# Decoder layer, expert stage: moments of h ahead of the low half of W2, four buffers for gathered rows, TensorE's program written out

## The chip, the cores and the metric

The program runs on one core of one Trainium2 chip. The metric is the device time of one execution in microseconds (us); the lower, the better. The engines are called by their names: TensorE (PE in the rows; PEld is its weight load), VectorE (DVE), ScalarE (ACT), GpSimd (POOL) and SyncE (SP). SP and POOL issue the stage's DMAs.

## The reference

A decoder layer in float32 on x of shape (8, 224, 512): self-attention, cross-attention over a context of 750 rows, and a mixture of experts, each with a residual and a layernorm. The change is in the experts:

```python
probs = softmax(x_flat @ Wr + br); topk_w, topk_idx = top_k(probs, 2)      # 16 experts, 1792 tokens
h = einsum('nc,ech->neh', x_flat, W1) + b1
h = layernorm(h, g1, be1)                                                  # over 512 values
h = gelu(h, approximate=False)
expert_out = einsum('neh,eho->neo', h, W2) + b2
y_flat = sum(take_along_axis(expert_out, topk_idx) * topk_w)
```

## The kernel before

The stages run one after the other: `self_attention`, `cross_attention` twice, `output_router`, `experts` (with `routing` at its head) and `combine`. `routing` sorts the 3584 pairs of token and expert into tiles of 128 slots that each have one expert; there are N = 43 tiles, of which the last ones may hold no token. `experts` works through them so that even and odd positions come from the two halves of the list (`tile`): each of the two weight buffers then sees its expert change only when its half moves on to the next one. A load of W1 (2048 KB, already split into a high and a low part) or of W2 (1024 KB) whose expert is that of the buffer is skipped by a condition (`wait_changed`).

A product of two float32 matrices is three passes in a reduced format (`matmul3`): high by high, high by low, low by high. So each operand is split: ScalarE rounds the high part, VectorE subtracts to get the low part. For tile i the work is:

- GpSimd gathers 128 rows of x by an indirect DMA into `x` (two buffers, 256 KB);
- TensorE transposes them (line 1982), ScalarE makes `xT_hi` (L1891), VectorE `xT_lo` (L1943);
- TensorE makes h in a PSUM bank: one matmul for the bias (L1968) and twelve (L89 to L91);
- VectorE takes the moments of h with `bn_stats` (L1951) and `bn_aggr` (L1956); GpSimd makes the inverse root and the shift (L82, L84, L1872, "the root" below);
- ScalarE writes `normed` (L1894) and TensorE transposes it (L1998), ScalarE takes the gelu (L1909) and `g_hi` (L1913), VectorE `g_lo` (L1959);
- ScalarE makes `w2_hi` (L1905) and VectorE `w2_lo` (L1947), each over 128x2048 values, for every tile, whether W2 was loaded anew or not (in the rows these are `ex_w_hi` and `ex_w_lo`);
- TensorE makes y in another bank (13 matmuls), ScalarE copies it out (L1900), GpSimd scatters it (L1857).

The order of work on each engine is written by hand, in a `body(u, p)` for position i = 2u + p. TensorE: transposes of x(i+1), h(i), transposes of normed(i-1), y(i-2). ScalarE: `xT_hi`(i+1), `normed`(i-1), copy of y(i-3), `w2_hi`(i-1), gelu and `g_hi` of i-1. VectorE: `xT_lo`(i+1), `w2_lo`(i-1), moments of h(i), `g_lo`(i-1), with two small comparisons (L1933) between. SP: W1 of i+1 once h(i-1) is done, then gamma and beta and W2 of i-1. GpSimd: gather(i+2), scatter(i-3), root(i), so the gather of x(i+2) comes behind root(i-1), and each root waits for whatever DMAs stand before it. Each scatter waits until the one before it has landed.

`steps` runs bodies -1 to 5 written out, 6 to 41 in a hardware loop of 18 turns of two bodies, and the rest written out again; GpSimd's program is written out in full in any case.

## Time and profile before

| | |
|---|---|
| median of 3 runs | 2699.83 us (2694.93 to 2700.45) |
| profiled execution, its own time | 2691.08 us |
| span of its profile | 2689.5 us |
| experts, first transpose of x to last scatter issued | 2223.2 to 2621.3 us of the span |
| TensorE busy in the whole span | 2329.4 us (87%) |
| VectorE, ScalarE, GpSimd busy | 1472.1, 1055.0, 704.4 us |
| mean granted TensorE clock | 0.942 of 2.4 GHz |

The span is what lies between the first and the last instruction of the profiled execution; the rest of its own time lies around it. The stage of the experts is 398 us of it. In the table "busy" of TensorE counts modelled ends of pipelined matmuls, so the starts of its instructions say more than their durations. A row of the timeline gives start, duration, engine, line, operation, output and inputs, shapes, count, and in brackets how long the engine was idle before it and what ended that.

### The profile page before, as it was taken

How to read it: one execution, taken by the hardware profiler on the slowest of the kernel's cores; microseconds unless marked ns; L12 is line 12 of the kernel's file. 1: busy time of each engine (PE TensorE's matmuls, PEld its weight loads, DVE VectorE, ACT ScalarE, POOL GpSimd, SP SyncE). 2: the span in 40 equal slices, each digit the busy share in tenths (PEclk: the TensorE clock that was granted, in tenths of full speed). 3: DMA queues.
4: the chain of work that ended last, by engine and by line, in shares of the span. 5: the costliest groups of instructions: out<-in, count | busy, mean ns of one | idle time of the engine just before them, and what ended most of it. 6: DMA issues, size and time to landing. Idle time of an engine off the chain costs nothing. (4 is left out here: it accounts for less than half of the span.)

```text
span 2689.5 us, 40452 instructions
## 1 busy us (share of the span) xinstructions
PE 2329.4 (87%) x13671; PEld 2077.3 (77%) x13671; DVE 1472.1 (55%) x2802; ACT 1055.0 (39%) x1975; POOL 704.4 (26%) x749
## 2 busy tenths in 40 slices
PE   6999599999999999959999999999996947888870
PEld 5999588989988989848898898998995735666660
DVE  4444346547547547454564654754755865555545
ACT  2111124435435335333452443543533105665651
POOL 4666412212112113131221221211211313333330
PEclk9999799999999999969999999999998968998995
DMA  6777522021021121021201202102103425656327
GB/s 232 256 252 241 201 80 66 1 66 33 33 66 25 41 66 25 7 104 60 67 20 46 63 3 66 32 35 66 25 8 121 124 105 199 238 189 222 110 94 223
DMA packets 116579, 263.13 MB, mean 98 GB/s; under 512 B 15124, under 2 KB 56196, under 8 KB 114340
## 3 DMA queue, kind: packets, MB, share of 16 engines
q1 hardware_dynamic: 96052, 189.05, 22.0%
q0 software_dynamic: 20192, 72.89, 7.9%
q8 instruction: 34, 0.56, 0.1%
q10 hardware_dynamic: 272, 0.39, 0.0%
q14 instruction: 29, 0.24, 0.0%
HBM read 273.17 MB, written 70.91 MB: 128 GB/s over the span
## 5 line engine op out<-in xcount | busy, mean ns | idle before, releaser
L836 POOL TENSOR_SCALAR xa_probs<-xa_probs,xa_stat 112x752 f32<-112x752 f32 x256 | 227.9, 894 | 1207.3 <-DVE xa_stat L1022 1207.3
L89 PE MATMUL xa_ring<-xa_ctx_hi,xa_wk_hi 128*128 128x376 f32 x1024 | 349.9, 342 | 66.2 <-POOL xa_ctx_lo L824 49.0
L90 PE MATMUL xa_ring<-xa_ctx_lo,xa_wk_hi 128*128 128x376 f32 x1024 | 346.8, 339 | 0.0
L91 PE MATMUL xa_ring<-xa_ctx_hi,xa_wk_lo 128*128 128x376 f32 x1024 | 345.9, 338 | 0.0
L981 DVE TENSOR_TENSOR xa_v<-xa_ring,xa_v 128x512 fp32r<-128x512 f32 x96 | 66.4, 692 | 451.9 <-ACT xa_v L873 443.3
L89 PE MATMUL xa_ring<-xa_wv_hi,xa_ctx_hi 128*128 128x512 f32 (+1 forms) x768 | 306.4, 399 | 4.4 <-DVE xa_k L989 3.4
L898 ACT ACTIVATE xa_probs<-xa_scores,xa_stat 112x752 f32<-112x752 f32 x256 | 227.4, 889 | 205.6 <-DVE xa_stat L1012 199.1
L90 PE MATMUL xa_ring<-xa_wv_lo,xa_ctx_hi 128*128 128x512 f32 (+1 forms) x768 | 302.9, 394 | 0.0
L91 PE MATMUL xa_ring<-xa_wv_hi,xa_ctx_lo 128*128 128x512 f32 (+1 forms) x768 | 302.4, 394 | 0.0
L89 PEld LDWEIGHTS xa_ring<-xa_ctx_hi,xa_wk_hi 128*128 128x128 f32 x1024 | 196.9, 192 | 74.3 <-issue 49.4
L873 ACT CAST xa_v<-xa_ring 128x512 fp32r<-128x512 f32 x96 | 56.3, 587 | 497.9 <-PE xa_ring L91 408.3
L1009 DVE TENSOR_REDUCE xa_stat<-xa_scores 112x1 f32<-112x752 f32 x256 | 238.6, 932 | 0.5
L997 DVE TENSOR_TENSOR xa_pT_lo<-xa_ring,xa_pT_hi 128x448 fp32r<-128x448 f32 x384 | 216.6, 619 | 16.7 <-ACT xa_pT_hi L886 13.0
L1142 PE MATMUL xa_ring<-xa_pT_hi,xa_v 128*128 128x224 f32 (+1 forms) x768 | 187.7, 284 | 41.8 <-DVE xa_pT_lo L997 36.2
L989 DVE TENSOR_TENSOR xa_k<-xa_ring,xa_k 64x376 fp32r<-64x376 f32 (+1 forms) x256 | 140.0, 547 | 146.7 <-ACT xa_k L880 145.0
L880 ACT CAST xa_k<-xa_ring 64x376 fp32r<-64x376 f32 (+1 forms) x256 | 119.9, 468 | 203.1 <-PE xa_ring L91 189.6
L90 PEld LDWEIGHTS xa_ring<-xa_ctx_lo,xa_wk_hi 128*128 128x128 f32 x1024 | 196.7, 192 | 0.0
L91 PEld LDWEIGHTS xa_ring<-xa_ctx_hi,xa_wk_lo 128*128 128x128 f32 x1024 | 196.3, 192 | 0.0
L1142 PEld LDWEIGHTS xa_ring<-xa_pT_hi,xa_v 128*128 128x128 f32 (+1 forms) x768 | 151.7, 197 | 53.7 <-DVE xa_pT_lo L997 46.5
L1142 PE MATMUL xa_ring<-xa_pT_lo,xa_v 128*128 128x224 f32 (+1 forms) x768 | 186.0, 283 | 0.0
L1119 PE MATMUL xa_scores<-xa_k,xa_q_hi 128*112 128x376 f32 x512 | 177.2, 346 | 9.8 <-DVE xa_k L989 9.8
L886 ACT CAST xa_pT_hi<-xa_ring 128x448 fp32r<-128x448 f32 x384 | 181.3, 539 | 8.4 <-PE xa_ring L1130 3.2
(271 smaller groups left out, 5209.3 us busy)
## 6 DMA issues: line engine op xcount, KB each, us to landing
ex_w<-w_split_scratch SPq DMA_DIRECT2D x43, 2048.0 KB
xa_raw<-in_ctxT_dram SPq DMA_DIRECT2D x62, 750.0 KB, 6.0
ex_w_raw<-in_L_ffn_W_dram SPq DMA_DIRECT2D x43, 1024.0 KB
w_split_scratch<-sa_e_split POOLq DMA_DIRECT2D x32, 1024.0 KB, 5.3
sa_e_raw<-in_L_ffn_W_dram POOLq DMA_DIRECT2D x32, 512.0 KB, 6.9
xa_q_raw<-qT_scratch SPq DMA_DIRECT2D x32, 448.0 KB, 6.5
qT_scratch<-sa_xq SPq DMA_DIRECT2D x8, 896.0 KB, 5.5
oT_scratch<-xa_oT SPq DMA_DIRECT2D x16, 448.0 KB, 3.1
```

The lines of the kernel that those rows point to most:

```text
L89: pe.matmul(out, stat_hi, mov_hi, start=first, stop=False)
L90: pe.matmul(out, stat_hi, mov_lo, start=False, stop=False)
L91: return pe.matmul(out, stat_lo, mov_hi, start=False, stop=last)
L836: pool.tensor_scalar(probs[:, h % 2, j, 0:KW], probs[:, h % 2, j, 0:KW], stat[:, h, j, 3:4], 1.0, ALU.mult, ALU.mult).then_inc(probs_ready, 1)
L880: act.copy(k[0:DH, (2 * pair + i) % 4, n * HALF:n * HALF + width], bank("keys", pair, n)[i * DH:(i + 1) * DH, 0:width]).then_inc(key_first, 1)
L886: act.copy(pT_hi[:, 2 * n:2 * n + 2, :].rearrange("p t s -> p (t s)"), bank("transposes", h, n)[:, 0:2 * S]).then_inc(ring_first, 1)
L898: act.activation(probs[:, h % 2, j, 0:KW].rearrange("p (i s) -> p i s", i=2), s_bank[j][0:QT, :, 0:HALF], ACT.Exp, bias=stat[:, h, j, 1:2] ...
L989: ins = dve.tensor_tensor(k[(slice(DH, 128), *part)], bank("keys", pair, n)[i * DH:(i + 1) * DH, 0:width], as_f32(k[(slice(0, DH), *part)] ...
L997: dve.tensor_tensor(pT_lo[part].rearrange("p t s -> p (t s)"), bank("transposes", h, n)[:, 0:2 * S], as_f32(pT_hi[part]).rearrange("p t s ...
L1009: dve.tensor_reduce(stat[:, h, j, 0:1], s_bank[j][0:QT, :, 0:HALF], mybir.AxisListType.XY, ALU.max)\
L1119: last = pe.matmul(s_bank[j][0:QT, i, 0:HALF], q[:, h, j * QT:(j + 1) * QT], k[:, h % 4, i * HALF:(i + 1) * HALF], start=(n == 0), stop=(n ...
L1142: last = pe.matmul(bank("product", h)[:, 0:S], v[0:rows, t, h].rearrange("p i d -> p (i d)"), p[0:rows, t, :], start=(t == 0 and n == 0), ...
```

## The change

Four edits, all in `experts`:

- VectorE's `w2_lo`(i-1), with its wait for `w2_hi`, moves from before the moments of h(i) to behind them (before `g_lo`(i-1)). In its old place stands the comparison for y's bias, with a wait of its own for y(i-3). A wait for VectorE's own `bn_aggr` of the tile before stands ahead of `bn_stats`.
- Gathered rows have four buffers with a semaphore each (`AHEAD = 4`). Four gathers are issued at the start, gather(i+3) in position i, and it stands behind scatter(i-3), not ahead of it.
- TensorE's transposes read buffer (i+1) mod 4.
- TensorE's bodies -1 to 44 are written out one by one; the hardware loop is gone for TensorE alone. This also lets the buffer number be a constant.

```diff
-        x = two("x", [128, D])
+        AHEAD = 4
+        x = [m.sb(f"x{n}", [128, D]) for n in range(AHEAD)]
...
             def gather(i):
                 pool.wait_ge(codes_ready, 2)
-                if i >= 2:
-                    pool.wait_ge(xT_full, i - 1)
+                if i >= AHEAD:
+                    pool.wait_ge(xT_full, i - AHEAD + 1)
...
-            gather(0)
-            gather(1)
+            for i in range(AHEAD):
+                gather(i)
             for i in range(N + 3):
-                if i + 2 < N:
-                    gather(i + 2)
                 if i >= 3:
                     scatter(i - 3)
+                if i and i + AHEAD - 1 < N:
+                    gather(i + AHEAD - 1)
                 if i < N:
                     pool.wait_ge(mv_ready, i + 1)
...
                 if real(j):
-                    dve.wait_ge(w2_hi_done, j + 1)
-                    dve.tensor_tensor(w2_lo[q][:], w2_raw[q][:], as_f32(w2_hi[q][:]), ALU.subtract).then_inc(w2_done, 1)
+                    if not known_below(j, 2):
+                        dve.wait_ge(y_full, j - 1)
                     pick(tile(u, p, -1), pick2[q][:], pick2_done)
                 if real(i):
                     dve.wait_ge(h_full, i + 1)
+                    if not known_below(i, 1):
+                        dve.wait_ge(mv_ready, i)
                     dve.bn_stats(bn[:], h_bank[p][:, :]).then_inc(dve_steps, 1)
...
                     dve.bn_aggr(mv[:], bn[:]).then_inc(mv_ready, 1)
                 if real(j):
+                    dve.wait_ge(w2_hi_done, j + 1)
+                    dve.tensor_tensor(w2_lo[q][:], w2_raw[q][:], as_f32(w2_hi[q][:]), ALU.subtract).then_inc(w2_done, 1)
                     dve.wait_ge(g_hi_done, j + 1)
...
-                    pe.wait_ge(x_loaded[q], loads(u, p, 1))
-                    if not known_below(i, 0):
+                    n = (i + 1) % AHEAD
+                    pe.wait_ge(x_loaded[n], ((i + 1) // AHEAD + 1) * 16)
+                    if i >= 0:
                         pe.wait_ge(xT_done, i + 1)
...
-            steps(pe, body, 1, 2)
+            for i in range(-1, N + 2):
+                body(i // 2, i % 2)
```

## Rows read from the trace of the kernel before

**Rows 1.** The waits of TensorE from 2223 to 2620 us: total, times, longest.
```profile
PE ex_xT L1982 <- DMA ex_x<-x_scratch,rt_token_i: 43.1, 12, 5.7
PE ex_gT L1998 <- ACT ex_normed L1894: 30.5, 20, 3.6
```

**Rows 2.** Busy time by stretch: length, then PE, PEld, DVE, ACT, POOL, clock, DMA.
```profile
2241.00:2602.40 361.40, 301.18 (x1360) 237.87 (x1359) 188.02 (x279) 225.83 (x359) 131.16 (x200) 0.94 0.52 179
```

**Rows 3.** The timeline of one turn of TensorE, positions 14 and 15.
```profile
2354.69 0.60 PE L1998 MATMUL ex_gT<-ex_ident,ex_normed 128*128 128x128 f32 x4
...
2358.16 0.60 PE L1982 MATMUL ex_xT<-ex_ident,ex_x 128*128 128x128 f32 x4
...
2358.87 0.59 ACT L1891 CAST ex_xT_hi<-ex_xT 128x512 fp32r<-128x512 f32 x1 [1.38 <-PE ex_xT L1982]
...
2361.63 0.60 PE L1998 MATMUL ex_gT<-ex_ident,ex_normed 128*128 128x128 f32 x4
```

**Rows 4.** The timeline from `normed` to the next `normed`, tiles 38 and 39.
```profile
2574.99 0.78 ACT L1894 ACTIVATE ex_normed<-ex_h,ex_rs 128x512 f32<-128x512 f32 x1 [2.67 <-POOL ex_rs L1872]
...
2576.13 1.92 ACT L1905 CAST ex_w_hi<-ex_w_raw 128x2048 fp32r<-128x2048 f32 x1
...
2576.76 1.01 POOL L1857 DMA_INDIRECT y_scratch<-ex_y,rt_code_i  x1 [0.30 <-issue]
...
2578.08 2.29 DVE L1947 TENSOR_TENSOR ex_w_lo<-ex_w_raw,ex_w_hi 128x2048 fp32r<-128x2048 f32 x1 [3.50 <-ACT ex_w_hi L1905]
...
2579.34 0.60 PE L1982 MATMUL ex_xT<-ex_ident,ex_x 128*128 128x128 f32 x4
2579.49 0.62 ACT L1913 CAST ex_g_hi<-ex_g 128x512 fp32r<-128x512 f32 x1
...
2581.36 0.18 DVE L1956 BATCH_NORM_AGGREGATE ex_mv<-ex_bn 128x2 f32<-128x6 f32 x1 [0.17 <-DVE ex_bn L1951]
2581.45 0.66 DVE L1959 TENSOR_TENSOR ex_g_lo<-ex_g,ex_g_hi 128x512 fp32r<-128x512 f32 x1
2581.74 0.43 POOL L82 TENSOR_SCALAR ex_mv<-ex_mv 128x1 f32<-128x1 f32 x1 [3.97 <-DVE ex_mv L1956]
...
2583.32 0.78 ACT L1894 ACTIVATE ex_normed<-ex_h,ex_rs 128x512 f32<-128x512 f32 x1 [2.73 <-POOL ex_rs L1872]
```

**Rows 5.** The timeline at position 10: W1 of tile 11 and its rows of x.
```profile
2304.57 0.34 SPq L1806 DMA_DIRECT2D ex_w<-w_split_scratch  x1
...
2313.56 1.11 PE L1982 MATMUL ex_xT<-ex_ident,ex_x 128*128 128x128 f32 x4 [3.83 <-DMA ex_x<-x_scratch,rt_token_i]
```

**Rows 6.** All 43 gathers (line 1848), from issue to landing.
```profile
DMA to landing us min/median/max: 3.3/3.5/8.8
```

**Rows 7.** The timeline: W2 of tile 11, then W1 of 17 ahead of W2 of 15.
```profile
2329.30 0.39 SPq L1814 DMA_DIRECT2D ex_w_raw<-in_L_ffn_W_dram  x1
...
2334.66 1.91 ACT L1905 CAST ex_w_hi<-ex_w_raw 128x2048 fp32r<-128x2048 f32 x1 [1.01 <-DMA ex_w_raw<-in_L_ffn_W_dram]
...
2362.08 0.34 SPq L1806 DMA_DIRECT2D ex_w<-w_split_scratch  x1
...
2364.63 0.38 SPq L1814 DMA_DIRECT2D ex_w_raw<-in_L_ffn_W_dram  x1
...
2373.92 1.90 ACT L1905 CAST ex_w_hi<-ex_w_raw 128x2048 fp32r<-128x2048 f32 x1 [3.65 <-DMA ex_w_raw<-in_L_ffn_W_dram]
```

**Rows 8.** The timeline, GpSimd's first step of a root with VectorE idle.
```profile
2601.14 0.18 POOL L82 TENSOR_SCALAR ex_mv<-ex_mv 128x1 f32<-128x1 f32 x1 [4.16 <-DVE ex_mv L1956]
```

**Rows 9.** Busy time from 2248 to 2254 us, within the bodies written out.
```profile
2248.00:2254.00 6.00, 6.00 (x32) 4.92 (x31) 1.69 (x4) 2.75 (x5) 3.52 (x5) 1.00 0.87 255
```

**Rows 10.** The timeline: start of h for tiles 2 and 42, last transposes.
```profile
2241.17 0.78 PE L1968 MATMUL ex_h<-ex_bias,ex_pick 128*128 128x512 f32 x1
...
2602.36 0.39 PE L1968 MATMUL ex_h<-ex_bias,ex_pick 128*128 128x512 f32 x1
...
2611.72 0.69 PE L1998 MATMUL ex_gT<-ex_ident,ex_normed 128*128 128x128 f32 x4 [2.71 <-ACT ex_normed L1894]
```

More of the change, by code:

```diff
@@ L1734, in experts @@
         setup_pool, zeroed = m.sem("setup_pool"), m.sem("zeroed")
-        w1_loaded, w2_loaded, gb_loaded, x_loaded = sems("w1_loaded"), sems("w2_loaded"), sems("gb_loaded"), sems("x_loaded")
+        w1_loaded, w2_loaded, gb_loaded = sems("w1_loaded"), sems("w2_loaded"), sems("gb_loaded")
+        x_loaded = [m.sem(f"x_loaded{n}") for n in range(AHEAD)]
         w2_hi_done, w2_done = m.sem("w2_hi_done"), m.sem("w2_done")
@@ L1844, in gather @@
                 pool.wait_ge(codes_ready, 2)
-                if i >= 2:
-                    pool.wait_ge(xT_full, i - 1)
+                if i >= AHEAD:
+                    pool.wait_ge(xT_full, i - AHEAD + 1)
                 t = tile(i // 2, i % 2)
-                pool.indirect_dma_start(x[i % 2][:], None, x2_rows,
+                pool.indirect_dma_start(x[i % AHEAD][:], None, x2_rows,
                                         bass.IndirectOffsetOnAxis(ap=token_i[:, t:t + 1].bitcast(U32), axis=0))\
-                    .then_inc(x_loaded[i % 2], 16)
+                    .then_inc(x_loaded[i % AHEAD], 16)
             def scatter(i):
@@ L1977, in body @@
                 if real(i + 1):
-                    pe.wait_ge(x_loaded[q], loads(u, p, 1))
-                    if not known_below(i, 0):
+                    n = (i + 1) % AHEAD
+                    pe.wait_ge(x_loaded[n], ((i + 1) // AHEAD + 1) * 16)
+                    if i >= 0:
                         pe.wait_ge(xT_done, i + 1)
                     for t in range(KD):
-                        last = pe.transpose(x_bank[:, t * SLOT:(t + 1) * SLOT], x[q][:, t * 128:(t + 1) * 128], ident[:])
+                        last = pe.transpose(x_bank[:, t * SLOT:(t + 1) * SLOT], x[n][:, t * 128:(t + 1) * 128], ident[:])
                     last.then_inc(xT_full, 1)
```

## Prediction

> **What bounds the stage now.** I read three views of the trace in this order: the waits of TensorE, the busy time by stretch, and the timeline of single turns. Only the experts are touched; the combine that follows waits for their last scatters, so what the stage saves is saved in the end.
>
> TensorE is the engine to look at. It waits 43.1 us for gathered rows of x (5.7 of them for the very first, which no edit touches) and 30.5 us for `normed` [rows 1]. Between the start of h(2) at 2241.2 and of h(42) at 2602.4 lie 40 turns in 361.2 us, 9.03 us each [rows 10]. In one turn without a wait the transposes of `normed` start 6.94 us apart [rows 3]; 40 of those are 277.6 us. The excess is 83.6 us: 361.4 - 301.2 = 60.2 us of idle time in that stretch, and the rest, 23.4 us, because work ran slower: behind a long idle time the four transposes take 1.11 us instead of 0.60, as 1.2 GHz gives instead of 2.4 [rows 2, 3, 5].
>
> The wait for `normed` is a ring through four engines [rows 4]. From the start n of `normed` at 2574.99: `w2_hi` at n+1.14, `w2_lo` at n+3.09, the moments behind it (aggregate at n+6.37), root, next `normed` at n+8.33. So a turn can't be shorter than 8.33 us, where TensorE needs 6.94.
>
> The wait for x is another matter. W1 of tile 11 is issued at 2304.57, the gather of x(11) a moment later, and TensorE can transpose only at 2313.56, 9.0 us after W1's issue, with 3.8 us idle; a gather takes 3.5 us in the median and 8.8 at most [rows 5, 6]. It comes in with the weights ahead of it.
>
> **The change, step by step.** Let T be the start of the transposes of `normed` (h of position i has just ended). A turn without waits has the next at T+6.94, transposes of x at T+3.47, `xT_hi` at T+4.18 to 4.77 [rows 3].
>
> *Gathers.* In position i the gather fetches x(i+3), needed at T+3.47+6.94 = T+10.4. It is issued near T+1, and the slowest landing is 8.8 us: T+9.8. In time, with 0.6 us to spare. I take all x waits but the first two as gone (for h(2) W1 itself lands only about 9.0 us after its issue, so its start stays). Two to four gathers at the head follow one another at about 1 us and hide behind the first transposes: nothing.
>
> *Moments.* The ring without `w2_lo` in it: aggregate of h(i) at about T+1.1 (it needs only h: `bn_stats` at 0.2, 0.69 long, and 0.17 between them), root 1.96 us later (2581.36 to 2583.32) [rows 4]: T+3.1. ScalarE gets to `normed` only behind `xT_hi`, at T+4.77, and TensorE wants it finished at T+6.94, so it may start up to T+6.1. The ring is gone, unless the next point closes it again.
>
> *`w2_lo` beside the root.* GpSimd's first step takes 0.18 us with VectorE idle but 0.43 beside `g_lo`, and ends 0.06 us behind it (2581.45+0.66 = 2582.11; 2581.74+0.43 = 2582.17) [rows 4, 8]. So it is held by that VectorE instruction with two inputs in SBUF. `w2_lo` is such an instruction, 2.29 us long, and will start 0.1 us behind the aggregate, as `g_lo` does now, ahead of the root's first step, and `g_lo` comes right behind it. The new ring is: n to `w2_lo` 3.09; to the end of `w2_lo` and `g_lo` 2.29+0.66; 0.06; from the end of the first step to `normed` 1.15 (2582.17 to 2583.32): 7.25 us. If the root slips in between the two, it is 6.6 us and does not bind. Bounds 6.94 and 7.25 a turn; I take the middle, 7.1. SP's rows tell a load (0.34 to 0.39 us) [rows 5, 7] from a skipped one (0.07 to 0.09): in these 40 turns W2 is loaded 14 times and W1, with that of tile 42, 15 times. The ring applies where W2 is not loaded, 26 turns (a late `w2_hi` starts `w2_lo` behind the root): 26 x 0.16 = 4.2 us; bounds 0 and 8.1.
>
> *The loads come too late for a faster ring.* SP issues W2 of tile i at T+3.0 (2364.63 against 2361.63) [rows 3, 7]. Alone it is 5.36 us from issue to `w2_hi` (2329.30 to 2334.66): T+8.4. `w2_hi` to `g_hi` is 3.36, then 0.62, `xT_hi` 0.59, `normed` 0.78, 0.05 to TensorE: 5.40 us, due at T+13.88, so it may start up to T+8.48 [rows 3, 4]. Just in time: nothing, with the rival below for its failure. But where W1 of i+2 is loaded in front, W2 of i lands 2373.92-2361.63 = 12.3 us behind T [rows 3, 7]: 3.8 us late. Both are loaded together twice (W1 of 7 with W2 of 5; 17 with 15): 7.6 us. Stalls of this length can be followed by the slow clock: the row with 3.83 us of idle time [rows 5] is one of seven waits for x of 3.5 to 5 us that are, and 23.4 us over seven is 3.3 each; two of them 6.6. Bounds 0 and 6.6, and I take 5, since 3.8 us is at the lower end of the seven. W1 of i+2 is issued at T+0.45 and lands 9.0 us later, T+9.5; h(i+2) starts at T+10.76: nothing.
>
> *TensorE written out.* The loop body is about seventy weight loads and as many matmuls for two tiles. In the second turn shown, position 40 is the head of a loop turn, and its transposes of x at 2579.34 have no idle time in front [rows 4]: the branch back costs nothing today, so nothing is returned. Tiles 0 to 5 run written out today, with TensorE busy 6.00 of 6.00 us and DMA at 0.87 [rows 9]: no price either. The Trainium skill ("Runtime: NRT & Kernel Launch", Instruction fetch mechanics) says that a taken branch whose target is outside the instruction window stalls, and that kernels therefore prefer full unrolling. By that rule this edit would bring a gain of its own; the trace shows no such stall at the loop's head, so the sum by the row is 0, and no row shows what the rule would add.
>
> *Tail.* The last transposes wait 2.71 us for a `normed` held up by `w2_lo`(41) [rows 10]; of these I take 2.3; bounds 0 and 2.7. The other new waits (y(i-3), the aggregate before) are long done when they are reached: nothing.
>
> **Sum.** 277.6 + 1.1 (slow clock at h(2), which stays: its turn is 8.0 us long) + 4.2 + 7.6 + 5 = 295.5 us for the 40 turns against 361.2: 65.7 saved, with the tail 68.0. The profiled execution's own 2691.08 becomes 2623. Its median is 8.75 above that, at 2699.83; I take the saving from the median: **2632 us**, 2.5% less. Its own range, from the bounds (0 or 8.1 for the ring, 0 or 6.6 for the clock, stalls 0 or 12, the median itself within 5): 2612 to 2645.
>
> **Rivals.**
>
> 1. *The gather is held too* (23%). Scatter(i-3) starts at n+1.77 and takes 1.01; the gather now stands behind it, 0.30 later: n+3.08, just where `w2_lo` starts, n+3.09 [rows 4]. Before, the gather stood ahead of the scatter and was done. If the gather waits for `w2_lo` and `g_lo` (2.95) and then runs 1.04, with the root behind (0.1+0.18+1.15), the ring is 3.09+2.95+1.04+1.43 = 8.51 us: as slow as today. 26 turns at 1.57 instead of 0.16: +36.7, 2669 us. What stays is the gain on x. No gather or scatter runs beside either instruction in this trace, so neither side has a row. The Trainium skill ("SBUF — State Buffer", Who interferes with whom) says that a VectorE instruction with two SBUF inputs contends with a GpSimd instruction that reads SBUF, not with one that only writes it; the rows of the root agree, and a gather reads its row numbers from SBUF, if only for a part of its time. Hence the chance is not small.
> 2. *W2 is late in every turn that loads it* (12%). The margin is 0.1 us for 12 further turns. At 1 to 2 us of stall each: +12 to +24, 2644 to 2656.
> 3. *Slower: fetching TensorE's instructions* (3%). Its stream must now be read for each of 36 tiles while weights load. If a fetch waited as a gather does, 8.8-3.5 = 5.3 us, in each of the 15 turns that load W1, that is 80 us: 2712. It decides from 68/15 = 4.5 us each. Rows 9 speak against it.
> 4. *No change* (2%): DMA bound. The stretch moves 179 GB/s on average, and 255 in the six microseconds of rows 9, so the same bytes fit in less time.
> 5. The forecast, 57%; the last 3% for more than it gives.
>
> **Chances.** The runs of before span 0.2%, so that is about what can be told from no change. Faster: the forecast, rivals 1 and 2 and the surplus, 95%; the same 2%; slower 3%. The range that leaves out less than 2 in 10 reaches over rival 1: 2612 to 2672.
>
> **What would show it.** TensorE's wait for x in the stage falls to about 11 us; turns without a load are 6.94 to 7.25 us apart. GpSimd's line 82 grows from 0.43 us to two or three: the port. If the gather (line 1848) grows by a microsecond or more beyond the 1.0 of its like [rows 4], rival 1. ScalarE's waits for W2 at line 1905 rise. The prediction is wrong if turns stay above 8 us, or if TensorE shows idle time that ends in no engine and no DMA.

## The result, and the profile after

The changed kernel takes 2639.54 us in the median of four runs (2635.8 to 2643.4), beside 2700.14 us for the kernel before on the same chip: a ratio of 0.9776, with a 95% interval of 0.9754 to 0.9799. That is 60.6 us less; 68 were forecast. Its profiled execution took 2643.4 us, with a span of 2641.9. Of all executions in this document one stands apart and is in no ratio: 11,720 us, one of the six of e12, whose median of 2626.1 would be 2625.8 without it.

The waits of TensorE in the stage, from 2221 to 2640 us of the changed kernel's span (total, times, longest); they answer to [rows 1]:

```profile
PE ex_gT L2005 <- ACT ex_normed L1896: 18.8, 11, 3.9
...
PE ex_xT L1989 <- DMA ex_x<-x_scratch,rt_token_i: 5.7, 1, 5.7
PE ex_h L1974 <- issue: 4.3, 1, 4.3
```

Of twelve waits for rows of x the first is left; of 20 waits for `normed` eleven are left. The third row is h(2), which waits for W1(2) itself. Then the busy time from the start of h(2) to that of h(42), as in [rows 2]:

```profile
2249.43:2555.24 305.81, 289.49 (x1357) 232.67 (x1358) 191.22 (x280) 224.25 (x359) 175.79 (x195) 0.96 0.61 211
```

The 40 turns take 305.8 us where they took 361.2: 55.4 saved. TensorE's idle time is 305.8 - 289.5 = 16.3 us (60.2 before), and 289.5 - 277.6 = 11.9 us more work time than 40 turns of 6.94 at the full clock (23.4 before). From the first gather to the end of the last scatter the stage takes 346.8 us instead of 402.8, so 56.0 saved. In this one execution the stage started 8.6 us later in the span than in that of before, which is why the two spans differ by 47.6 only. The other 4.6 us of the difference of the medians have no place in the traces; the runs of before alone spread over 9.5.

Twenty-seven of the 40 turns are 6.92 to 6.95 us apart. The timeline of one, around tile 38 (start, duration; in brackets the idle time before it and what ended that):

```profile
2522.09 0.78 ACT L1896 ACTIVATE ex_normed<-ex_h,ex_rs 128x512 f32<-128x512 f32 x1 [0.22 <-POOL ex_rs L1874]
...
2524.04 0.60 PE L2005 MATMUL ex_gT<-ex_ident,ex_normed 128*128 128x128 f32 x4
...
2525.01 0.99 POOL L1850 DMA_INDIRECT ex_x<-x_scratch,rt_token_i  x1 [0.30 <-issue]
...
2525.22 2.26 DVE L1963 TENSOR_TENSOR ex_w_lo<-ex_w_raw,ex_w_hi 128x2048 fp32r<-128x2048 f32 x1
...
2526.06 1.47 POOL L82 TENSOR_SCALAR ex_mv<-ex_mv 128x1 f32<-128x1 f32 x1
...
2527.40 0.69 DVE L1965 TENSOR_TENSOR ex_g_lo<-ex_g,ex_g_hi 128x512 fp32r<-128x512 f32 x1
...
2527.62 0.90 POOL L84 TENSOR_TENSOR ex_rs<-ex_mv,ex_minus_half 128x1 f32<-128x1 f32 x1
...
2528.73 0.27 POOL L1874 TENSOR_SCALAR ex_rs<-ex_mv,ex_rs 128x1 f32<-128x1 f32 x1 [0.21 <-POOL ex_rs L84]
...
2529.03 0.78 ACT L1896 ACTIVATE ex_normed<-ex_h,ex_rs 128x512 f32<-128x512 f32 x1 [0.30 <-POOL ex_rs L1874]
...
2530.97 0.60 PE L2005 MATMUL ex_gT<-ex_ident,ex_normed 128*128 128x128 f32 x4
```

Read it as the ring of the prediction. `w2_lo` starts 3.13 us after `normed` and ends at 2527.48. The root's first step (L82) starts under it and ends at 2527.53, 0.05 us behind it: it was held, and slips in between `w2_lo` and `g_lo`. The second (L84) is held by `g_lo`, 0.90 us instead of the 0.57 that is its median before. The next `normed` starts 6.94 us after the last, which is TensorE's own pace. The ring could do 6.90: 3.09 from `normed` to `w2_lo` [rows 4], and 3.81 from there to the next `normed` (2525.22 to 2529.03). So it stays below TensorE's turn, by very little. The gather started 0.21 us ahead of `w2_lo` and took 0.99 us: not held.

What is left in TensorE's eleven waits for `normed` has three causes. **First, W2 behind W1**, as forecast, twice. Timeline of the turn of tile 5:

```profile
2274.88 0.60 PE L2005 MATMUL ex_gT<-ex_ident,ex_normed 128*128 128x128 f32 x4
...
2275.33 0.34 SPq L1808 DMA_DIRECT2D ex_w<-w_split_scratch  x1
...
2277.90 0.38 SPq L1816 DMA_DIRECT2D ex_w_raw<-in_L_ffn_W_dram  x1
...
2287.65 1.90 ACT L1907 CAST ex_w_hi<-ex_w_raw 128x2048 fp32r<-128x2048 f32 x1 [5.50 <-DMA ex_w_raw<-in_L_ffn_W_dram]
...
2292.83 1.11 PE L2005 MATMUL ex_gT<-ex_ident,ex_normed 128*128 128x128 f32 x4 [3.90 <-ACT ex_normed L1896]
```

W2 is there 12.8 us after the transposes at 2274.88 (forecast: 12.3), and TensorE waits 3.90 (forecast: 3.8). The second time the turn before was itself 1.7 us long, and 2.16 are left. **Second, a scatter that waits for the landing of the one before**, which I hadn't priced:

```profile
2339.13 0.34 SPq L1808 DMA_DIRECT2D ex_w<-w_split_scratch  x1
...
2340.07 1.06 POOL L1859 DMA_INDIRECT y_scratch<-ex_y,rt_code_i  x1 [1.58 <-ACT ex_y L1902]
...
2348.55 2.29 DVE L1963 TENSOR_TENSOR ex_w_lo<-ex_w_raw,ex_w_hi 128x2048 fp32r<-128x2048 f32 x1 [0.93 <-ACT ex_w_hi L1907]
...
2348.89 2.90 POOL L1859 DMA_INDIRECT y_scratch<-ex_y,rt_code_i  x1 [3.47 <-DMA y_scratch<-ex_y,rt_code_i]
...
2352.10 0.99 POOL L1850 DMA_INDIRECT ex_x<-x_scratch,rt_token_i  x1 [0.30 <-issue]
...
2353.16 0.18 POOL L82 TENSOR_SCALAR ex_mv<-ex_mv 128x1 f32<-128x1 f32 x1
...
2354.51 0.78 ACT L1896 ACTIVATE ex_normed<-ex_h,ex_rs 128x512 f32<-128x512 f32 x1 [3.04 <-POOL ex_rs L1874]
...
2355.34 0.66 PE L2005 MATMUL ex_gT<-ex_ident,ex_normed 128*128 128x128 f32 x4 [1.87 <-ACT ex_normed L1896]
```

The scatter at 2340.07 is issued 0.94 us behind a load of W1 and lands only 8.8 us later. The next scatter stands waiting until 2348.89, by then `w2_lo` is running, and it takes 2.90 us instead of 1.06, which is 0.95 us past the end of `w2_lo` (2350.84); gather and root queue behind it. Five waits of TensorE (1.50, 1.87, 1.68, 1.89, 1.85: 8.8 us) follow such a scatter; all five scatters had stood waiting for 3.5 to 5.1 us, began with `w2_lo` under way, and took 1.25 to 2.90 us. They differ in what made them late: the one of 1.50 us follows a scatter that was held for only 0.2 us. What the five scatters took beyond 1.06 us comes to 5.9 us, so by that estimate about two thirds of the 8.8 us are the hold and the rest is the late start. **Third**, three short waits (0.52, 0.49, 0.46): behind a gather held for 2.73 us, behind a slightly late W2, and behind a root whose last step began under `w2_lo`:

```profile
2467.99 2.29 DVE L1963 TENSOR_TENSOR ex_w_lo<-ex_w_raw,ex_w_hi 128x2048 fp32r<-128x2048 f32 x1 [2.18 <-ACT ex_w_hi L1907]
...
2468.39 2.55 POOL L1874 TENSOR_SCALAR ex_rs<-ex_mv,ex_rs 128x1 f32<-128x1 f32 x1 [0.21 <-POOL ex_rs L84]
...
2470.20 0.69 DVE L1965 TENSOR_TENSOR ex_g_lo<-ex_g,ex_g_hi 128x512 fp32r<-128x512 f32 x1
```

This step did not get in between the two; it ends 0.05 us behind `g_lo`. With 3.90 and 2.16 the ten waits make 16.3. The eleventh wait (2.48) is in the tail:

```profile
2559.72 2.29 DVE L1963 TENSOR_TENSOR ex_w_lo<-ex_w_raw,ex_w_hi 128x2048 fp32r<-128x2048 f32 x1 [0.18 <-ACT ex_w_hi L1907]
2559.74 2.32 POOL L82 TENSOR_SCALAR ex_mv<-ex_mv 128x1 f32<-128x1 f32 x1 [0.51 <-DVE ex_mv L1960]
...
2564.39 1.11 PE L2005 MATMUL ex_gT<-ex_ident,ex_normed 128*128 128x128 f32 x4 [2.48 <-ACT ex_normed L1896]
```

And GpSimd's own waits and rows in the stage, first from the view of its waits, then from that of the tile `ex_mv` (duration in ns, min/median/max):

```profile
POOL y_scratch L1859 <- DMA y_scratch<-ex_y,rt_code_i: 36.6, 10, 5.1
```

```profile
L82 POOL TENSOR_SCALAR ex_mv<-ex_mv x43: 181/1438/2321, 2241.8 to 2559.7; 128x1 f32<-128x1 f32 x43
L84 POOL TENSOR_TENSOR ex_rs<-ex_mv,ex_minus_half x43: 567/637/906, 2242.1 to 2562.1; 128x1 f32<-128x1 f32 x43
L1874 POOL TENSOR_SCALAR ex_rs<-ex_mv,ex_rs x43: 264/264/2550, 2242.9 to 2563.3; 128x1 f32<-128x1 f32 x43
```

Before, the wait of a scatter for the one ahead came to 1.4 us, once, and L82 to 426 ns in the median.

### The profile page after: what moved, and what is told of

It is laid out like the page before. It is cut to its first block and busy times, and to the rows that moved or that the text cites. A ratio compares the mean times of both kernels' runs of the same rounds, so it can differ in the third digit from the quotient of the medians.

```text
span 2641.9 us, 40455 instructions
## 1 busy us (share of the span) xinstructions
PE 2326.0 (88%) x13671; PEld 2080.4 (79%) x13671; DVE 1474.7 (56%) x2802; ACT 1054.0 (40%) x1975; POOL 757.3 (29%) x749
## 3 DMA queue, kind: packets, MB, share of 16 engines
q1 hardware_dynamic: 96052, 189.05, 22.3%
```

## The experiments

By the prediction the ring is opened by VectorE's new order, the waits for x go by the buffers (theory B in the expectations of e2 and e3), and the written-out program does nothing. Theory A differs in one point: the gather was late because the ring made the root late. Beside these stand the hold by VectorE (the port, rival 1) and, from the trace after, the scatter's wait. The table gives every run: the ratio to the kernel before on the same chip with its 95% interval, the median with that of before, the 40 turns from h(2) to h(42), TensorE's idle time in them, and its busy time above 277.6 us ("clock"). The change stands in the second line for comparison.

| run | ratio | median / before | 40 turns | idle | clock |
|---|---|---|---|---|---|
| before | 1 | | 361.2 | 60.2 | 23.4 |
| the change | 0.9776 [0.9754, 0.9799] | 2639.5 / 2700.1 | 305.8 | 16.3 | 11.9 |
| e1 written out alone | 1.0014 [0.9997, 1.0031] | 2701.1 / 2698.3 | 365.3 | 60.3 | 27.4 |
| e2 moments alone | 0.9781 [0.9755, 0.9808] | 2639.8 / 2698.3 | 309.6 | 22.3 | 9.7 |
| e3 all but the moments | 0.9944 [0.9922, 0.9966] | 2684.2 / 2698.3 | 340.9 | 47.9 | 15.5 |
| e7 gather first | 0.9759 [0.9739, 0.9778] | 2634.1 / 2698.3 | 299.8 | 15.2 | 7.0 |
| e4 `w2_lo` behind the root | 0.9774 [0.9756, 0.9792] | 2634.1 / 2692.3 | 300.1 | 11.6 | 10.9 |
| e5 `w2_lo` in four | 0.9770 [0.9747, 0.9792] | 2629.8 / 2692.3 | 295.5 | 12.0 | 5.9 |
| e8 e4 and e7 together | 0.9767 [0.9744, 0.9790] | 2627.4 / 2692.3 | 295.8 | 10.5 | 7.7 |
| e9 scatters freed | 0.9767 [0.9749, 0.9786] | 2633.2 / 2692.3 | 297.1 | 13.2 | 6.3 |
| e6 W2 ahead of W1 | 0.9825 [0.9812, 0.9839] | 2651.2 / 2700.1 | 312.9 | 24.1 | 11.3 |
| e10 e8 and e6 together | 0.9728 [0.9715, 0.9742] | 2625.4 / 2700.1 | 295.1 | 11.0 | 6.5 |
| e11 e5 and e9 together | 0.9753 [0.9740, 0.9767] | 2631.5 / 2700.1 | 293.5 | 9.6 | 6.3 |
| e12 e10, W1 last | 0.9750 [0.9734, 0.9766] | 2626.1 / 2693.8 | 293.5 | 11.6 | 4.2 |

A ratio here tells differences from about 0.3%; e2, e4, e5, e7, e8, e9, e11, e12 and the change have overlapping intervals, so what is said of the differences among these rests on their traces, one execution each. Medians are compared only beside their own before: that of e4, e5, e8 and e9 is 7.8 us below the one of the change, which is most of what these four seem to gain in the medians. In before and e1 TensorE's work and waits are the same in kind and the 40 turns differ by 4.1 us, nearly all of it in the clock column; a smaller difference between two traces says nothing by its total.

**e1, TensorE's program written out, alone.**

```diff
-            steps(pe, body, 1, 2)
+            for i in range(-1, N + 2):
+                body(i // 2, i % 2)
```

> The kernel before with TensorE's bodies written out and nothing else. Theory (the branch back costs nothing, and neither does reading the longer stream): 2700 us, within 5 of before; TensorE's waits as before, 43 us for x and 30 us for normed, and no wait that ends in no engine. [...] Rival two (the longer stream is fetched late behind weight loads): slower by up to 80 us, with idle time of TensorE in turns that load W1.

Its waits are those of before: x 44.8 us (10 times), `normed` 28.6 us (18 times), and the ratio holds 1. Writing TensorE out is worth nothing, as the row of position 40 had said [rows 4]. The run speaks for this loop alone; a branch that reaches further was not tried.

**e2, VectorE's new order alone.** Two buffers, the loop, and the gather ahead of the scatter, as before.

```diff
                 if real(j):
-                    dve.wait_ge(w2_hi_done, j + 1)
-                    dve.tensor_tensor(w2_lo[q][:], w2_raw[q][:], as_f32(w2_hi[q][:]), ALU.subtract).then_inc(w2_done, 1)
+                    if not known_below(j, 2):
+                        dve.wait_ge(y_full, j - 1)
                     pick(tile(u, p, -1), pick2[q][:], pick2_done)
                 if real(i):
                     dve.wait_ge(h_full, i + 1)
+                    if not known_below(i, 1):
+                        dve.wait_ge(mv_ready, i)
...
                     dve.bn_aggr(mv[:], bn[:]).then_inc(mv_ready, 1)
                 if real(j):
+                    dve.wait_ge(w2_hi_done, j + 1)
+                    dve.tensor_tensor(w2_lo[q][:], w2_raw[q][:], as_f32(w2_hi[q][:]), ALU.subtract).then_inc(w2_done, 1)
```

> The kernel before with VectorE's new order only: two buffers for x, gather ahead of scatter, TensorE's loop. Theory A (the late gather was itself a result of the ring: root(i-1) came so late that the gather behind it was issued a microsecond after the next W1; with an early root it is issued five microseconds ahead of that load): nearly all of the gain, 2640 us within 8, TensorE's wait for x in the stage under 12 us beside the first. Since the gather then stands at 0.4 us behind the start of normed and the low half of W2 at 3.1, GpSimd's gather and scatter stay at about 1.0 us each. Theory B (the two waits are separate, each with its own edit): only the 30 us for normed and part of the slow clock go; x still costs 30 us or more, 2665 us within 8.

Nearly the whole gain: 51.6 of 55.4 us in the 40 turns, and a ratio beside that of the change. The two rows of TensorE's waits:

```profile
PE ex_xT L1986 <- DMA ex_x<-x_scratch,rt_token_i: 23.7, 8, 6.0
PE ex_gT L2002 <- ACT ex_normed L1894: 12.4, 8, 4.4
```

The wait for x falls from 43.1 to 23.7 us with two buffers still. A gather stands behind the root of the tile before on GpSimd; when the root comes sooner, so does the gather, and fewer of them fall in behind W1. What theory A wanted here was less yet (under 12 us beside the first, and it is 17.7), so the buffers do take away some. It missed in another part too: four gathers (2.99 to 3.12 us) and one scatter (2.51) are held. And the scatters' waits for the landing of the one before are already 32.5 us (11 times) here, where before had 1.4: they come with VectorE's new order, not with that of the gathers.

**e3, everything but VectorE's order.**

```diff
                 if real(j):
-                    if not known_below(j, 2):
-                        dve.wait_ge(y_full, j - 1)
+                    dve.wait_ge(w2_hi_done, j + 1)
+                    dve.tensor_tensor(w2_lo[q][:], w2_raw[q][:], as_f32(w2_hi[q][:]), ALU.subtract).then_inc(w2_done, 1)
                     pick(tile(u, p, -1), pick2[q][:], pick2_done)
...
-                    if not known_below(i, 1):
-                        dve.wait_ge(mv_ready, i)
...
                 if real(j):
-                    dve.wait_ge(w2_hi_done, j + 1)
-                    dve.tensor_tensor(w2_lo[q][:], w2_raw[q][:], as_f32(w2_hi[q][:]), ALU.subtract).then_inc(w2_done, 1)
```

> The changed kernel with VectorE's old order: four buffers, scatter ahead of gather, TensorE written out. The ring over the low half of W2 and the moments stays at 8.3 us a turn, 40 turns are 333 us against 361 before. Theory A and B both: no wait for x behind the first, turns of 8.3 us without exception where nothing else is late, 2672 us within 8. With theory A the sum of the two gains taken alone (this one and that of the moments alone) is much more than the gain of both together; with theory B it is about equal to it. Rival (gathers were late because DMA is full, not because of where they stand): waits for x stay above 20 us.

I expected 2672 us and it took 2684. The waits for x are gone, but their room is taken by those for `normed`:

```profile
PE ex_gT L2001 <- ACT ex_normed L1896: 54.1, 35, 5.7
PE ex_xT L1985 <- DMA ex_x<-x_scratch,rt_token_i: 5.7, 1, 5.7
```

Turns are 8.33 us apart almost throughout: by my reading a stall for x had also been time in which the ring caught up. Four buffers save 20.3 us without the new order, and with it (305.8 against e2's 309.6) 3.8, which is within what two traces differ by; the two savings alone, 51.6 and 20.3, add up to more than the 55.4 of both, as theory A has it.

**e7, the change with the gather ahead of the scatter.**

```diff
-                if i >= 3:
-                    scatter(i - 3)
                 if i and i + AHEAD - 1 < N:
                     gather(i + AHEAD - 1)
+                if i >= 3:
+                    scatter(i - 3)
```

> The changed kernel with gather(i+3) back ahead of scatter(i-3). Theory (five gathers and five scatters that start while VectorE forms the low half of W2 are held until it and g_lo are through, 1.65 to 2.92 us instead of 1.0, and that with scatters waiting for the one before makes six of the eleven waits for normed, 9 us and some slow clock behind them): the gather leaves the place beside the low half, fewer are held, 5 to 9 us faster than the changed kernel, about 2633 us, waits for normed about 10 us instead of 18.8. Rival (what holds up the root is the scatter's wait for the landing of the scatter before, behind a W1 load; the gather only stands in line): same as the changed kernel within 4 us, the held scatters stay.

The 40 turns are 6.0 us shorter than the change's in this trace, but 4.9 of these are in the clock column. TensorE waits 17.2 us for `normed` (12 times) where the theory had about 10, so the theory is not borne out. Two gathers are held (2.83 and 3.07 us) and now seven scatters (1.4 to 2.8): the hold moves to whatever stands last before `w2_lo` starts. Compared with e2, which has this order too, four buffers are worth 309.6 - 299.8 = 9.8 us.

**e4, `w2_lo` waits until the root has been used**, so that nothing of GpSimd's root lies beside it.

```diff
+                    if real(i):
+                        dve.wait_ge(norm_ready, i + 1)
                     dve.wait_ge(w2_hi_done, j + 1)
```

> The changed kernel; VectorE's low half of W2 waits in addition until GpSimd's root of the same turn is done. Theory (a GpSimd instruction that starts while VectorE subtracts from two SBUF inputs is held to its end: line 82 takes 1.44 us in the median instead of 0.18, five gathers and five scatters up to 2.9): line 82 back at 0.18 to 0.2 us, no gather above 1.2, waits of TensorE for normed in the 40 turns from 16.3 to about 8 us (those of late W2 stay), 4 to 8 us faster than the changed kernel, about 2633. Rival (the hold costs nothing, since in an undisturbed turn TensorE waits for nothing with it; the disturbed turns are due to scatters that wait for the one before): line 82 falls and the time stays within 3 us of the changed kernel. A third way: the low half now ends later, beside the next scatter, and it is the scatters that are held: slower by a few us.

**e5, `w2_lo` in four subtractions.**

```diff
-                    dve.tensor_tensor(w2_lo[q][:], w2_raw[q][:], as_f32(w2_hi[q][:]), ALU.subtract).then_inc(w2_done, 1)
+                    for t in range(KD):
+                        ins = dve.tensor_tensor(w2_lo[q][:, t], w2_raw[q][:, t], as_f32(w2_hi[q][:, t]), ALU.subtract)
+                    ins.then_inc(w2_done, 1)
```

> The changed kernel with the low half of W2 as four subtractions of 128x512 instead of one of 128x2048. Theory (the hold lasts for one VectorE instruction, and GpSimd gets in between two): line 82 ends with the first piece, about 0.5 us instead of 1.44, held gathers and scatters last at most about 1.7 us, the time between the changed kernel's and that of the run with the wait. Rival (GpSimd is held for as long as VectorE has such work without a break): line 82 stays near 1.5 us and held gathers near 2.9.

The root's first step in e4, then in e5 (the tile's view, ns min/median/max):

```profile
L82 POOL TENSOR_SCALAR ex_mv<-ex_mv x43: 181/185/188, 2240.7 to 2552.3; 128x1 f32<-128x1 f32 x43
```

```profile
L82 POOL TENSOR_SCALAR ex_mv<-ex_mv x43: 180/324/717, 2234.9 to 2541.9; 128x1 f32<-128x1 f32 x43
```

So its 1.44 us in the change are the hold by `w2_lo` and nothing else: with nothing beside it the step takes 0.19 us each time, and beside pieces of a quarter of the size its longest is 0.72 us, about the 0.62 that one piece takes (2.46 us for four, in e5's timeline). In e5 no gather takes over 1.65 us (the change: 2.92) and no scatter over 1.5 us. The 40 turns shorten by 5.7 and 10.3 us in these traces, while the ratios lie with that of the change: the hold is real and costs at most a few us.

Both runs keep the scatters' waits for landings, 33.1 us (7 times) in e4 and 46.3 us (12 times) in e5, beside 36.6 in the change. TensorE's waits for `normed` fall all the same, from 18.8 us to 8.2 and 13.6. So most of what such a scatter costs comes with the hold, and the late landing alone costs less.

**e8, e4 and e7 together.**

> The two edits together: the low half of W2 waits for the root, and the gather stands ahead of the scatter. In an undisturbed turn gather, scatter and root now all lie before the low half. Theory of the hold: 2630 us or a little below, waits for normed only where W2 is late. Theory that only the scatters' waits matter: no faster than gather first alone, 2634.

A miss in one part: I expected no gather beside `w2_lo`, and 33 of 43 are. `w2_lo` now starts late enough to meet the next position's gather. One of them:

```profile
2517.35 2.29 DVE L1965 TENSOR_TENSOR ex_w_lo<-ex_w_raw,ex_w_hi 128x2048 fp32r<-128x2048 f32 x1 [1.55 <-POOL ex_rs L1874]
...
2517.78 2.78 POOL L1850 DMA_INDIRECT ex_x<-x_scratch,rt_token_i  x1 [0.46 <-DMA y_scratch<-ex_y,rt_code_i]
...
2519.56 0.69 DVE L1967 TENSOR_TENSOR ex_g_lo<-ex_g,ex_g_hi 128x512 fp32r<-128x512 f32 x1
```

It ends at 2520.56, 0.92 us behind the end of `w2_lo` and 0.31 us behind that of `g_lo`. And it harms nothing (295.8 us): the rows that it fetches are needed three turns later, and the root is due only after it. So a held gather is a price only where the root queues behind it.

**e9, scatters freed from each other.** The slots that hold no token all write to the same spare rows, and for that a scatter waits for the one before. Here odd positions have 128 spare rows of their own, and scatter i waits for scatter i-2 only. The routing makes three small operations more for it. The cut shows the wait alone.

```diff
-                if i:
-                    pool.wait_ge(y_stored[(i - 1) % 2], 16 * ((i - 1) // 2 + 1))
+                if i >= 2:
+                    pool.wait_ge(y_stored[i % 2], 16 * (i // 2))
```

> The changed kernel in which scatter(i) waits for the landing of scatter(i-2) instead of (i-1). So that two scatters in flight never write the same row, the unused slots of odd positions go to 128 spare rows of their own. Theory (GpSimd spent 36.6 us in ten waits for the landing of the scatter before, which comes late behind a W1 load, and gather and root stand behind it): those waits fall to near zero, and five or six of the eleven waits for normed go, 5 to 10 us faster than the changed kernel, 2630 to 2635. Rival (the port is the cause and the scatter's wait merely hides it): same within 3 us, held instructions as many as before.

The scatters' waits for landings (36.6 us, ten times) are gone, and with them the five stalls of 8.8 us behind such scatters; no scatter and no gather but the first ones is held. The 40 turns shorten by 8.7 us, but that the two numbers agree is chance: 5.6 us of it are clock and only 3.1 idle time, since other waits grew (the second one for a late W2 from 2.16 to 5.47 us). L82 stays at a median of 1.45 us. So the stalls are made by the scatter's wait and the hold together: without the wait no scatter begins under `w2_lo`, without the hold (e4) one that begins late delays the root little. What I hadn't priced is this pair. The hold of the root by itself costs nothing while the ring stays under TensorE's turn. The ratio (0.9767) doesn't tell e9 from the change.

**e6, W2 issued ahead of W1.**

```diff
+                if real(i - 1) and not known_below(i - 1, 2):
+                    e = expert_of(u, p, -1)
+                    load_w2(u, p, -1, e)
                 if real(i + 1) and not known_below(i + 1, 2):
                     load_w1(u, p, 1, expert_of(u, p, 1))
                 if real(i - 1) and not known_below(i - 1, 2):
-                    e = expert_of(u, p, -1)
-                    load_gb(u, p, -1, e)
-                    load_w2(u, p, -1, e)
+                    load_gb(u, p, -1, expert_of(u, p, -1))
```

> The changed kernel; SP issues W2 of i-1 ahead of W1 of i+1 (and gamma and beta behind both). Theory (two of the stalls, 3.9 and 2.2 us with slow clock behind them, come from W2 standing behind a W1 load): ScalarE's waits for W2 fall from 17.7 us to under 5, and TensorE's wait of 3.9 us for normed goes. Against that W1 is issued 1.2 us later in every turn, and about 2.5 later where W2 is loaded, and lands near T+10.5 where h starts at T+10.8: if it misses, TensorE waits at the start of h. I expect the two to balance: within 4 us of the changed kernel. Rival one (W1 has slack): 6 us faster. Rival two (W1 misses in all of its 15 loads, and gamma and beta come later still): slower than the changed kernel by 10 us.

Slower than the change, with intervals apart (2651.2 us), where I had expected the two effects to balance. The wait of ScalarE for W2 is gone, and no start of h but the first waits for W1, against what my second rival had said. The cost comes through GpSimd: the scatters' waits for landings grow to 58.2 us (15 times) and 13 scatters are held for 1.9 to 3.0 us. One of them:

```profile
2344.46 2.75 POOL L1860 DMA_INDIRECT y_scratch<-ex_y,rt_code_i  x1 [3.62 <-DMA y_scratch<-ex_y,rt_code_i]
...
2347.51 0.99 POOL L1851 DMA_INDIRECT ex_x<-x_scratch,rt_token_i  x1 [0.30 <-issue]
2348.57 0.18 POOL L82 TENSOR_SCALAR ex_mv<-ex_mv 128x1 f32<-128x1 f32 x1
```

Why more scatters land late when W2 goes first was not separated: W1 is issued later within the turn, but no run varied that alone.

**e10, e8 and e6 together**: W2 first, `w2_lo` behind the root, the gather ahead of the scatter.

> The same order of loads on top of the run in which the low half waits for the root and the gather stands ahead of the scatter. There the 40 turns took 295.8 us, ScalarE waited 32 us for W2, and TensorE 5.3 for normed and 6.8 for g_lo. Theory (what is left above 277.6 us is late W2): 40 turns in 285 to 290 us. Rival (DMA is full: what W2 gains W1 loses): 293 to 300 us, with new waits of TensorE at the start of h.

The best ratio, 0.9728 with an interval apart from those of the change and of e6. W2 first made the change slower (0.9825 against 0.9776); on e8 it costs nothing (0.9728 against 0.9767, intervals 0.0002 apart). That fits a price paid in the queue in front of the root: the scatters still wait 38.7 us (14 times) for landings in e10, but the root no longer stands beside `w2_lo`. It did not reach the 285 to 290 us of the theory; 295.1 came, in the rival's range (293 to 300), though at the start of h there is only one new wait, of 0.7 us. TensorE's and ScalarE's waits in it:

```profile
PE ex_y_bank L1977 <- DVE ex_g_lo L1968: 10.3, 11, 1.5
...
PE ex_gT L2008 <- ACT ex_normed L1897: 2.0, 3, 0.8
```

```profile
ACT ex_g L1912 <- DMA ex_gb<-in_ffn_gb_dram: 32.0, 13, 5.0
ACT ex_w_hi L1908 <- DMA ex_w_raw<-in_L_ffn_W_dram: 6.9, 6, 2.3
```

**e12, e10 with gamma and beta ahead of W1**, to see whether those 32.0 us are what is left.

```diff
                     load_w2(u, p, -1, e)
+                    load_gb(u, p, -1, e)
                 if real(i + 1) and not known_below(i + 1, 2):
                     load_w1(u, p, 1, expert_of(u, p, 1))
-                if real(i - 1) and not known_below(i - 1, 2):
-                    load_gb(u, p, -1, expert_of(u, p, -1))
```

> On SP W2 of tile i-1 first, then its gamma and beta, then W1 of tile i+1; the low half of W2 still waits for the root and the gather stands ahead of the scatter, as in the run before (W2 first and the wait: 2625.4 us, 0.9728 of the kernel before, 295.1 us for the 40 turns, of which 277.6 floor; ScalarE waited 32.0 us, 13 times, for gamma and beta that had been issued behind a W1 of 2048 KB). Theory, that this wait is what still costs there: it falls to a few us, TensorE's idle time in the 40 turns falls from 11.0 to 5 or less, the 40 turns take 286 to 290 us, the time is 2617 to 2621 us, ratio 0.970 to 0.971. Rival, that the wait for gamma and beta lies mostly beside TensorE's own work: of 32.0 us only what comes through to TensorE's waits counts, and these (2.0 for normed, 10.3 for g_lo) have other causes too; the 40 turns stay at 293 to 296 and the ratio at 0.9715 to 0.974. Second rival: W1 issued a little later (it now waits for what stands before gamma and beta too, the gelu two tiles back) comes late for h, the start of h shows waits for W1, and the time rises above 2626 us.

ScalarE's wait for gamma and beta is gone altogether, and nothing comes of it. Idle time is 11.6 us (11.0 in e10), and the ratio 0.9750 (0.9728), with overlapping intervals. The first rival of that expectation holds, with the ratio 0.001 above its range; of the second there is a trace, two waits of 0.8 and 0.7 us at the start of h. What TensorE waits for is `g_lo`, as in e10: `w2_lo`, put off until the root has been used, puts off `g_lo` behind it. TensorE's waits for it:

```profile
PE ex_y_bank L1976 <- DVE ex_g_lo L1967: 11.1, 9, 1.5
```

**e11, e5 and e9 together**: the other pair that removes both the hold and the scatters' wait.

> The low half in four pieces and the scatter that waits for the last but one, together. Alone they took 295.5 and 297.1 us for the 40 turns, against 305.8 in the changed kernel. Theory (two causes, each of which shows only in part alone): 290 us. Rival (each alone already takes away what the root was late by; the rest is late loads): 295 to 298 us.

With 293.5 us it ends between the figures of theory (290) and rival (295 to 298), nearer to the rival. Of the idle time that is left (9.6 us) 7.65 stand in two waits for `normed` behind a late W2 (4.21 and 3.44), 1.2 in one for rows of x and 0.5 in two short ones; ScalarE waits 27.3 us (11 times) for W2: the loads, not the port.

## Why the prediction was right, and what it mis-sized

The sign, the mechanism of the gain and the time were right: 2639.5 lies 7.5 above 2632, within the likeliest case's own range (2612 to 2645). That it came so close is in part luck, as the sum below shows. By its steps:

- **Floor and ring.** 277.6 us stands: 27 turns at 6.92 to 6.95. The ring was forecast at 6.6 to 7.25 and priced at 7.1, +4.2 us; it is 6.90 to 6.94, since the root's first step does slip in between `w2_lo` and `g_lo`. The forecast for that case was 6.6; 0.3 us more come from L84, held by `g_lo`. Measured: 0.
- **The port.** Right in kind. L82 went from 0.43 to 1.44 us, where I had said two or three, and e4 takes all of it away.
- **The waits for x.** Gone, as forecast, but not by the buffers alone, as that step had it ("The wait for x is another matter."). e2 removes 19.4 of the 43.1 us with two buffers; the gather was late in part because the ring had made the root late. In time the order of VectorE carries 51.6 of 55.4 us.
- **W2 behind W1.** Twice, at 3.90 and 2.16 us: 6.1 for 7.6.
- **The step that failed in size: "The other new waits (y(i-3), the aggregate before) are long done when they are reached: nothing."** The waits that it names are indeed no cost. What I looked at were the waits that the diff adds. An old one, the scatter's for the landing of the one before, grew from 1.4 to 36.6 us on GpSimd. Five scatters so delayed began under `w2_lo`, and their stalls cost 14.6 us: 8.8 of TensorE's idle time and 5.8 of clock. e9, without the wait, lacks them; in e4, without the hold, no wait for `normed` but those for a late W2 is above 0.6 us. That the wait grows with a shorter turn is my reading: 1.4 us at 9.0 us a turn, 10.5 at 8.5 (e3), 32.5 at 7.7 (e2), 36.6 at 7.6. The median landing of a scatter moved too, from 3.1 us before to 4.7 in the change, and no run separates the two.
- **Slow clock.** 11.9 us for 6.1 (5 and 1.1). The prediction had two stalls followed by it, and there are five. By turns it is 1.5 us in that of h(2) (granted clock 0.80), 2.6 and 1.7 behind the two waits for a late W2 (0.75 and 0.84), and 1.8 in each of three turns behind the scatter stalls of 1.87, 1.89 and 1.85 us (0.84 each). Shorter stalls cost 0.2 us each at a granted clock of 1.00. The transposes right behind the stall of 1.87 us still take 0.66; the clock is at 0.50 (1.2 GHz) from 0.7 to 4.1 us behind their start. The length of the stall doesn't decide it alone. Busy time in the turn with 1.87 us idle of the change, then in one with 3.51 us idle of e9:

```profile
2350.19:2360.84 10.65, 8.78 (x38) 6.64 (x36) 6.42 (x10) 6.33 (x11) 7.18 (x8) 0.84 0.93 333
```

```profile
2279.80:2290.45 10.65, 7.14 (x37) 5.58 (x36) 6.28 (x8) 8.98 (x15) 3.15 (x5) 1.00 0.94 352
```

- **Written out.** 0, and e1 shows it.
- **Tail.** 2.3 forecast, 0.3 gained (19.6 us from h(42) to the end of the last scatter, 19.9 before). I had thought the last `normed` would no longer be held up by a `w2_lo`; now it is held up by `w2_lo`(41) through the port, L82 for 2.32 us, and TensorE waits 2.48 us instead of 2.71.

The sum: 277.6 + 16.3 idle + 11.9 = 305.8 for 295.5. The 14.6 us of the scatter stalls were not in it, nor 2.1 of the three short waits; against them stand 4.2 priced for the ring and 2.2 for W2 and its clock that didn't come. Errors that partly cancel, and medians that differ by 4.6 us more than the traces, put the time 7.5 us from the forecast.

**Rival 1** (the gather held in 26 turns, 2669 us) has the right mechanism, but the wrong count and length. It took the gather to wait for `g_lo` too; held ones end 0.86 to 0.95 us behind `w2_lo`, so `g_lo` adds nothing. In a turn without delay the gather starts 0.21 us before `w2_lo` and isn't held. Beyond the four of the head, four gathers are held and five scatters, the scatters and at least three of the gathers in turns that were late for another reason (a late W2 or landing); e8 shows that even 33 of them can be had for nothing. **Rival 2** came as a stall only where W1 stands in front (and one of 0.49 us). **Rivals 3 and 4** are out by e1 and by the result.

What stays open: why W2 ahead of W1 makes more scatters land late (e6); and whether the last 16 us or so above 277.6 can be had. In e10 and e12 the idle part of them is mostly the wait for `g_lo`, the price of putting `w2_lo` off; in e11, without that, it is late W2. The four pieces and the freed scatters with W2 first were not tried together.

## What to carry to other kernels

When a change shortens a turn, go through every wait of the queues that the critical path crosses, the old ones too, and ask of each whether what it waits for still arrives within the new turn: the scatters, which waited 1.4 us in all at 9.0 us a turn, waited 36.6 at 7.6. Then ask what such a wait pushes together: it was dear only where the delayed scatter fell under `w2_lo`. Savings that come from stalls on one engine's queue don't add up: 51.6 and 20.3 alone made 55.4 together, by my reading since one stall hides the other. And a hold of an engine is priced by what queues behind it, not by its length.

## What the runs showed of the hardware

- GpSimd's instructions, indirect gathers and scatters among them, are held when they start while VectorE subtracts two operands in SBUF: gathers 2.78 us instead of 0.99, in 33 of 43 cases of e8. The Trainium skill ("SBUF — State Buffer", Who interferes with whom) says that such an instruction contends with GpSimd instructions that read SBUF, and infers that the making of DMA descriptors, which needs the write side, isn't touched. The first half agrees with L82 (0.19 us alone, 1.44 beside `w2_lo`). For an indirect DMA the measurement decides: it is held.
- A held gather or scatter ends 0.86 to 0.95 us behind the end of `w2_lo` (nine in the change, 33 in e8), whether `g_lo` follows at once or 1.5 us later, as behind the scatter at 2412.84:

```profile
2411.35 2.29 DVE L1963 TENSOR_TENSOR ex_w_lo<-ex_w_raw,ex_w_hi 128x2048 fp32r<-128x2048 f32 x1 [0.64 <-ACT ex_w_hi L1907]
...
2412.84 1.75 POOL L1859 DMA_INDIRECT y_scratch<-ex_y,rt_code_i  x1 [4.62 <-DMA y_scratch<-ex_y,rt_code_i]
...
2415.15 0.69 DVE L1965 TENSOR_TENSOR ex_g_lo<-ex_g,ex_g_hi 128x512 fp32r<-128x512 f32 x1 [1.51 <-ACT ex_g_hi L1915]
```

- Small steps differ: L82 gets through between `w2_lo` and `g_lo` (0.05 us behind the first), while L1874, when it starts under `w2_lo` and `g_lo` follows at once, ends 0.05 us behind `g_lo` (2.55 us at 2468.39).
- A gather or scatter that has begun 0.09 to 0.24 us earlier is not held: 0.98 to 1.08 us in 21 cases of the change, with `w2_lo` running beside it for most of that. `w2_lo` isn't longer for it either (2.26 us beside the gather at 2525.01, 2.29 at 2578.08 in [rows 4]).
